# Cross-attention of a one-layer Perceiver block: transposed probabilities replaced by scores computed twice, in two layouts

**Profiler page.** One profiled execution on the slowest core, in us unless ns is written; L12 is line 12 of the kernel. 1 busy time (PEld: TensorE's weight loads), 2 busy tenths in 40 slices (PEclk: granted clock), 3 DMA queues, 4 the chain that ended last, 5 costly groups with the idle time before them and its releaser, 6 DMA issues.

```text
span 563.8 us, 11691 instructions
## 1 busy us (share of the span) xinstructions
PE 543.1 (96%) x4772; PEld 488.8 (87%) x4772; DVE 355.0 (63%) x529; ACT 264.4 (47%) x463; POOL 85.8 (15%) x91
## 2 busy tenths in 40 slices
PE   7999899999999999999999999999799999999997
PEld 6999878999978999879999876784698999999996
DVE  6545777456685547584657575467566776676643
ACT  3215567123586134683224683565545555446521
POOL 4400561000742001822000002122000000000000
PEclk8999999999999999999999999999899999999999
DMA  8689923297822497722386893040426455546200
GB/s 299 192 229 236 241 73 103 77 223 194 219 77 72 111 246 183 172 79 66 81 219 141 230 410 141 2 151 1 141 88 220 150 178 196 209 163 223 74 1 37
DMA packets 34633, 86.64 MB, mean 154 GB/s; under 512 B 5373, under 2 KB 12541, under 8 KB 30344
## 3 DMA queue, kind: packets, MB, share of 16 engines
q1 hardware_dynamic: 25322, 66.18, 39.9%
q10 hardware_dynamic: 9264, 19.79, 11.5%
HBM read 59.20 MB, written 1.59 MB: 108 GB/s over the span
## 4 chain that ended last, share of the span: by engine, by line
PE 83%; DVE 6%; DMA 3%; issue 3%; ACT 3%; SPq 1%; ACTq 1%; DVEq 0%
PE TP L577 31%; PE O L577 11%; PE TP L709 10%; PE S L577 9%; PE O L724 6%; PE S L683 5%; PE TP L583 3%; PE S L583 2%; DVE nmx L1224 2%; SPq L407 1%; PE S L848 1%; PE O L583 1%; DMA wraw<-xwT 1%; ACT c_hi L978 1%; DMA craw<-ctxT 1%
## 5 line engine op out<-in xcount | busy, mean ns | idle before, releaser
L1022 ACT ACTIVATE prob<-S,nmx 128x1024 f32<-128x1024 f32 x64 | 71.7, 1120 | 39.0 <-DVE nmx L1224 37.5
L1224 DVE TENSOR_REDUCE nmx<-S 128x1 f32<-128x1024 f32 x64 | 77.9, 1217 | 13.3 <-PE S L683 13.3
L577 PE MATMUL TP<-c_hi,w_hi 128*128 128x256 f32 x256 | 75.4, 295 | 4.8 <-DVE c_lo L1179 2.4
L577 PE MATMUL TP<-c_hi,w_lo 128*128 128x256 f32 x256 | 73.2, 286 | 0.0
L577 PE MATMUL TP<-c_lo,w_hi 128*128 128x256 f32 x256 | 73.1, 286 | 0.0
L709 PE MATMUL TP<-ident,prob 128*128 128x128 f32 x512 | 66.7, 276 | 0.0
L709 PEld LDWEIGHTS TP<-ident,prob 128*128 128x128 f32 x512 | 57.1, 140 | 9.0 <-issue 4.8
L1334 DVE TENSOR_TENSOR e_lo<-eraw,e_hi 128x2048 fp32r<-128x2048 f32 x27 | 61.7, 2285 | 3.8 <-ACT e_hi L1074 3.7
L577 PE MATMUL TP<-x_hi,e_hi 128*128 128x256 f32 x216 | 61.8, 286 | 1.4 <-DVE x_lo L1376 1.4
L1268 DVE COPY pt<-TP 128x512 f32<-128x512 f32 x64 | 43.8, 685 | 30.6 <-PE TP L709 30.1
L577 PE MATMUL TP<-x_lo,e_hi 128*128 128x256 f32 x216 | 61.5, 285 | 0.0
(11 more groups left out here) (178 smaller groups left out, 1187.8 us busy)
## 6 DMA issues: line engine op xcount, KB each, us to landing
eraw<-w SPq DMA_DIRECT2D x27, 1024.0 KB, 4.8
kst<-pt SPq DMA_DIRECT2D x192, 128.0 KB, 3.6
craw<-ctxT ACTq DMA_DIRECT2D x29, 512.0 KB, 4.4
wraw<-xwT ACTq DMA_DIRECT2D x8, 512.0 KB, 5.3
craw<-ctxT SPq DMA_DIRECT2D x3, 512.0 KB, 8.8
qst<-q_parts SPq DMA_DIRECT2D x18, 64.0 KB, 2.7
prob<-xwT SPq DMA_DIRECT2D x1, 1024.0 KB, 9.6
q_parts<-prob SPq DMA_DIRECT2D x2, 512.0 KB, 4.2
```

Source lines behind the costliest of these rows:

```text
L577: mm = nc.tensor.matmul(out_ap, l, r, start=(ic == 0 and n == 0), stop=(ic == IC - 1 and n == 2))
L1022: nc.scalar.activation(home(h), S[:, 2 * (u % 2):2 * (u % 2) + 2, :].rearrange("p n k -> p (n k)"), ACT.Exp, bias=nmx[one], accum_out=den[ ...
L1224: nc.vector.tensor_reduce(nmx[:, h // HPC, half, h % HPC:h % HPC + 1], S[:, 2 * (u % 2):2 * (u % 2) + 2, :].rearrange("p n k -> p (n k)"), ...
```

**Timings so far.**

| what | before |
|---|---|
| time, median of 3 runs (lowest to highest) | 564.94 us (564.36 to 565.54) |
| time of the profiled execution | 565.6 us |
| its span on the core | 563.8 us |
| TensorE (PE) busy | 543.1 us, 96% |
| VectorE (DVE) busy | 355.0 us, 63% |
| ScalarE (ACT) busy | 264.4 us, 47% |
| GpSimd (POOL) busy | 85.8 us, 15% |
| granted TensorE clock, mean | 0.99 |
| bytes moved by DMA | 86.64 MB |

**Computes.**

```python
def _L0_xattn_ref(x, memory, mask, wq, bq, wk, bk, wv, bv, wo, bo):
    q = _split_heads(x @ wq.T + bq) / np.sqrt(HEAD_DIM)
    k = _split_heads(memory @ wk.T + bk)
    v = _split_heads(memory @ wv.T + bv)
    logit = jnp.einsum('bhqd,bhkd->bhqk', q, k)
    logit = jnp.where(mask[:, None, None, :], -jnp.inf, logit)
    weights = jax.nn.softmax(logit, axis=-1)
    out = jnp.einsum('bhqk,bhkd->bhqd', weights, v)
    return out.transpose(0, 2, 1, 3).reshape(B, Sq, DIM) @ wo.T + bo

x = x + _L0_xattn_ref(_layernorm(x), ctx_1024, mask, ...)
x = x + _L0_attn_ref(_layernorm(x), ...)
x = x + _L0_ffn_ref(_layernorm(x), ...)
```

**Change tried.** For a stage, the scores are now computed twice. First in quads (S): four heads side by side in the four banks of `S`, 512 keys each, queries in rows, the mask added by a product with one row of ones; VectorE takes four maxima at once over all 2048 columns. The maxima are spread over all rows through TensorE (M). Then in steps (T): 128 keys in rows, four heads of 128 queries in columns; VectorE subtracts the maxima, ScalarE takes the exponential with the mask as its bias, and the result goes to the value product (P) as it is. POOL adds up the probabilities of a step over the steps (`sum_step`), and TensorE sums over the rows at the end; in the second half of the last stage TensorE sums each step. The split context of a whole batch stays in SBUF, and keys and queries stay in full float32 without stacking. The keys of stage 0 are projected ahead of its first scores, those of a later stage beside the steps of the stage ahead. Parts of the self-attention of batch 0 are placed in the last stage (`LAST`). The core of the diff:

```diff
+QUARTERS = S2 // BANK
+QUADS = OC * QUARTERS
+STEPS = OC * KT
+GROUP = BANK // T
+GROUPS = STEPS // GROUP
+PR = 8
...
+        LAST = {0: [("bias", 0)], 1: [("oproj", 0), ("ln_sums", 0)], 2: [("ln_root", 0), ("ln_rows", 0)], 3: [("xT", 0)],
+                4: [("sq", 0)], 6: [("sk", 0)]}
...
         def order(s):
+            out = []
             if s == 0:
+                out += [("K", (0, 0)), ("C", 3), ("x", 0), ("K", (0, 1)), ("C", 4), ("q", 0), ("K", (0, 2)), ("C", 5), ("q", 1),
+                        ("K", (0, 3)), ("C", 6), ("mask", 0), ("K", (0, 4)), ("C", 7), ("K", (0, 5)), ("K", (0, 6)), ("K", (0, 7))]
+            for n in range(QUADS):
+                out += [("S", n), ("V", n)]
+                if n == 0 and s > 0:
+                    out += [("sums", s - 1)]
+                if n == QUARTERS:
+                    out += [("M", 0)]
+                if s == 0 and n < 2:
+                    out += [("W", n)]
+                if s == 1:
+                    out += [("C", NCH + n)]
+            for i in range(GROUPS):
+                out += [("T", t) for t in range(i * GROUP, (i + 1) * GROUP)]
+                out += [("M", 1)] * (i == 0)
+                out += [("K", (s + 1, i))] if s + 1 < STAGES else LAST.get(i, [])
+                if i > 0:
+                    out += [("P", t) for t in range((i - 1) * GROUP, i * GROUP)]
+            out += [("P", t) for t in range(STEPS - GROUP, STEPS)]
+            return out + ([("den", 0), ("sv", 0), ("sums", s)] if s + 1 == STAGES else [])
+        turns = [(what, n if what == "K" else (s, n)) for s in range(STAGES) for what, n in order(s) if what in ("K", "V", "M")]
+        turn = {key: i for i, key in enumerate(turns)}
...
+        def sum_on_tensor(s, t):
+            return s == STAGES - 1 and t >= KT
+        def sums_before(s, t):
+            return s * STEPS + min(t, KT if s == STAGES - 1 else STEPS)
...
+            def sum_step(s, t):
+                o, kt = t // KT, t % KT
+                pool.wait_ge(step_exp, s * STEPS + t + 1)
+                if kt == 0:
+                    if s > 0:
+                        pool.wait_ge(den_mm, s)
+                    i = nc.gpsimd.tensor_copy(acc[:, o, :], pt[:, t % PR, :])
+                else:
+                    pool.wait_ge(step_sum, sums_before(s, t))
+                    i = nc.gpsimd.tensor_tensor(acc[:, o, :], acc[:, o, :], pt[:, t % PR, :], ALU.add)
+                i.then_inc(step_sum, 1)
...
+            def quad(s, n):
+                o, r = n // QUARTERS, n % QUARTERS
+                oc, cols = heads(s, o)
+                keys = slice(r * BANK, (r + 1) * BANK)
+                if n == 0:
+                    pe.wait_ge(mask_rows_in, HPC * 16 * (s // 2 + 1))
                     if s == 0:
+                        pe.wait_ge(consts, 4)
                         pe.wait_ge(xT_out, B)
+                        pe.wait_ge(q_made, 2)
+                        pe.wait_ge(mask_cols_out, 1)
                     else:
+                        pe.wait_ge(step_sub, s * STEPS)
                 else:
+                    pe.wait_ge(quad_max, s * QUADS + n)
+                wait_turn(pe, "K", s, 2 * r + 1)
+                for g in range(HPC):
+                    row = slice(g * HD, g * HD + 1)
+                    nc.tensor.matmul(S[:, g, :], ones[row, :], mask_rows[row, keys], start=True, stop=False)
+                for g in range(HPC):
+                    rows = slice(g * HD, (g + 1) * HD)
+                    mm = nc.tensor.matmul(S[:, g, :], q_all[rows, oc, cols], kT[rows, s % 2, o, keys],
+                                          start=False, stop=True)
+                mm.then_inc(quad_mm, 1)
+            def spread_maxima(s, o):
+                pe.wait_ge(nm_made, s * OC + o + 1)
+                wait_bank("M", s, o)
+                for g in range(HPC):
+                    mm = nc.tensor.transpose(turn_bank("M", s, o)[:, g * T:(g + 1) * T],
+                                             nm[:, o, g:g + 1].to_broadcast([P, P]), ident[:, :])
+                mm.then_inc(bank_mm, 1)
+            def step_scores(s, t):
+                o, kt = t // KT, t % KT
+                oc, cols = heads(s, o)
+                if t == 0:
+                    pe.wait_ge(quad_max, (s + 1) * QUADS)
+                elif t % GROUP == 0:
+                    pe.wait_ge(step_sub, s * STEPS + t)
+                at = t % GROUP * T
+                for g in range(HPC):
+                    rows = slice(g * HD, (g + 1) * HD)
+                    mm = nc.tensor.matmul(S[:, g, at:at + T], kT[rows, s % 2, o, kt * P:(kt + 1) * P],
+                                          q_all[rows, oc, cols], start=True, stop=True)
+                mm.then_inc(step_mm, 1)
+            def sums(s, o):
+                for g in range(HPC):
+                    mm = nc.tensor.matmul(sums_of(s)[g * HD:(g + 1) * HD, o * T:(o + 1) * T], f32(ones[:, 0:HD]),
+                                          acc[:, o, g * T:(g + 1) * T], start=True, stop=True)
+                return mm
+            def times_v(s, t):
+                o, kt = t // KT, t % KT
+                pe.wait_ge(step_exp, s * STEPS + t + 1)
+                if t == 0:
+                    wait_turn(pe, "V", s, NCH - 1)
+                    if s > 0:
+                        pe.wait_ge(o_read, s)
+                for g in range(HPC):
+                    mm = nc.tensor.matmul(O[g * HD:(g + 1) * HD, o * T:(o + 1) * T], v[:, kt, o * HPC + g, :],
+                                          pt_of(t)[:, g, :], start=(kt == 0), stop=(kt == KT - 1))
+                if sum_on_tensor(s, t):
+                    if kt == 0:
+                        pe.wait_ge(xT_out, B + 1)
+                    for g in range(HPC):
+                        mm = nc.tensor.matmul(sums_of(s)[g * HD:(g + 1) * HD, o * T:(o + 1) * T], f32(ones[:, 0:HD]),
+                                              pt_of(t)[:, g, :], start=(kt == 0), stop=(kt == KT - 1))
+                mm.then_inc(step_pv, 1)
...
+            def keys_out(s, c):
+                at = turn["K", (s, c)]
+                act.wait_ge(bank_mm, at + 1)
+                if at == 0:
+                    act.wait_ge(bias_in, 32)
+                for o in range(OC):
+                    oc, _cols = heads(s, o)
+                    i = nc.scalar.activation(kT[:, s % 2, o, c * CK:(c + 1) * CK], turn_bank("K", s, c)[:, o * CK:(o + 1) * CK],
+                                             ACT.Identity, bias=bias_x[:, 1, oc:oc + 1])
+                i.then_inc(bank_out, 1)
+            def values_out(s, c):
+                act.wait_ge(bank_mm, turn["V", (s, c)] + 1)
+                nc.scalar.copy(v[:, 2 * c:2 * c + 2, :, :],
+                               turn_bank("V", s, c).rearrange("p (k h d) -> p k h d", k=2, h=HS)).then_inc(bank_out, 1)
+            def maxima_out(s, o):
+                act.wait_ge(bank_mm, turn["M", (s, o)] + 1)
+                nc.scalar.copy(nm_rep[:, o, :], turn_bank("M", s, o)).then_inc(bank_out, 1)
+            def step_exps(s, t):
+                act.wait_ge(step_sub, s * STEPS + t + 1)
+                if s == 0 and t == 0:
+                    act.wait_ge(mask_cols_out, 1)
+                nc.scalar.activation(pt[:, t % PR, :], pt[:, t % PR, :], ACT.Exp,
+                                     bias=mask_cols[:, s // 2, t % KT:t % KT + 1]).then_inc(step_exp, 1)
...
+            def maximum(s, n):
+                o, r = n // QUARTERS, n % QUARTERS
+                dve.wait_ge(quad_mm, s * QUADS + n + 1)
+                nc.vector.tensor_reduce(nmx[:, o, r, :], S[:, :, :], AX.X, ALU.max, negate=True).then_inc(quad_max, 1)
+                if r == QUARTERS - 1:
+                    dve.wait_ge(quad_max, s * QUADS + n + 1)
+                    nc.vector.tensor_reduce(nm[:, o, :], nmx[:, o].rearrange("p r g -> p g r"), AX.X, ALU.min).then_inc(nm_made, 1)
+            def subtract(s, t):
+                o, kt = t // KT, t % KT
+                dve.wait_ge(step_mm, s * STEPS + (t // GROUP + 1) * GROUP)
+                if kt == 0:
+                    wait_turn(dve, "M", s, o)
+                if s * STEPS + t >= PR:
+                    dve.wait_ge(step_pv, s * STEPS + t - PR + 1)
+                    dve.wait_ge(step_sum, sums_before(s, t - PR + 1))
+                at = t % GROUP * T
+                nc.vector.tensor_tensor(pt_of(t), S[:, :, at:at + T], nm_rep[:, o, :].rearrange("p (g t) -> p g t", g=HPC),
+                                        ALU.add).then_inc(step_sub, 1)
+            def outputs(s):
+                b = s // 2
+                dve.wait_ge(den_mm, s + 1)
+                nc.vector.reciprocal(rden[:, :], sums_of(s)).then_inc(den_out, 1)
+                dve.wait_ge(den_out, s + 1)
+                nc.vector.tensor_tensor(onorm[:, :], O[:, 0:OC * T], rden[:, :], ALU.mult).then_inc(o_read, 1)
+                dve.wait_ge(o_read, s + 1)
                 for o in range(OC):
```

(232 more changed lines are left out.)

601 lines of the change are left out of this document (129 added, 472 removed), and 3 rows, old and new, of the table out.

**After the run.** Slower: a run takes 3.8% more time than it did.

The changed kernel took 586.57 us (584.60 to 588.09) against 565.24 us for the kernel before: 1.0375 times as long, 95% interval 1.0337 to 1.0413. The profiled execution took 588.09 us with a span of 586.3 us and a mean granted clock of 0.967 (before: 565.6, 563.8 and 0.990). DMA moved 48.40 MB instead of 86.64.

What follows compares the result with a forecast made beforehand. TensorE was taken to bound every cross-attention stage. From 564.9 us, about 25 us won by the end of attention and perhaps 12 us by projecting batch 0 early, with 5 us returned for new waits, gave 532 us, between 510 and 564.

Steps and rivals of the forecast that it cites:

- where I had 33: Three cross-attention stages: about 11 us won in each, some 33 us in all.
- That TensorE bounds a stage, and that the projections stay: Cross-attention stages, 81.0 us apart before: TensorE works nearly throughout; the change keeps 16 projection chunks, 46 us a stage.
- A quad of first scores (four heads, 512 keys) costs about 0.7 us if four instructions run at once: First scores on TensorE: twelve instructions of 512 columns cost about 0.7 us a quad, 5.6 us a stage.
- A projection chunk of 256 context rows costs 2.89 us: Projections in a stage: each chunk keeps its 2.89 us, 16 of them taking 46 us.
- The second scores cost 8.8 us a stage: Second scores on TensorE: 256 instructions with 32 rows, 34 ns each for 128 columns, cost 8.8 us.
- Value products 7.5 us: Value products of a stage: they stay, at 1.88 us for 64 instructions, 7.5 us.
- My sum was 69: TensorE's work in a stage: 46 + 7.5 + 8.8 + 5.6 + 1 = 69 us, taken as 70 us.
- VectorE and POOL keep up, POOL just level: Beside TensorE's 4.9 us a step group: VectorE's subtractions 2.7 us, POOL 4.8 us and some waiting.
- The last stage wins less: Last cross-attention stage: with no projection under its steps it wins less than the about 11 us of other stages.
- The first stage loses a little: First cross-attention stage: all key chunks now precede the first scores, so it loses a little; no separate size given.
- Projecting batch 0 inside the last stage saves perhaps 12 us: Self-attention projections of batch 0, moved into the last cross-attention stage: perhaps 12 us more saved.
- The slower end that I named: First scores of 512 columns not overlapping: quads 2.5 us, 32 lose 58 us, kernel 590 us; slower had chance 0.17.

**Why the prediction was wrong.**

I forecast 532 us and a gain; the kernel took 586.6 us. The main cause has two halves. First, TensorE, which bounds a full stage, has nearly as much to do as before (77.6 us busy in a stage, 79.9 before), so three stages won 2.9 us where I had 33. Second, the last stage's steps have no projection beside them, and what was moved there did not fit between them: up to the second output projection the kernel is 27.9 us later. Two runs size the parts of this: with the last stage's key projections taken from beside the steps of the stage ahead, so that one more stage is bare, the kernel took 17.4 us more; with three quarters of the moved products (output projection, queries, keys and values of batch 0) left out it took 10.6 us less.

Point by point:

- *That TensorE bounds a stage, and that the projections stay*: right. In the steps TensorE stood still for nothing (41.0 of 41.0 us), and of a stage of 79.5 us it stood for about 2.
- *A quad of first scores (four heads, 512 keys) costs about 0.7 us if four instructions run at once*: the step that failed in the stage's sum. A quad cost 1.29 us, so eight a stage are 10.3 us and not 5.6. The overlap was nearly as forecast, the price of one instruction was not. My 0.7 us is what the 60 ns for 128 columns of a projection give when four run at once, and a projection's operands are rounded. The scores are in full float32, and an instruction of 512 columns in float32 takes 0.43 us over the whole array (eight in 3.44 us), where a rounded one takes 0.24 us (24 in 5.66 us). The row of the self-attention that I had, 32 float32 score instructions of 128 columns in 1.10 us, has as many columns as a quad's eight of 512, and these took 1.07 us with the mask's four products left out (6.0 us less for the kernel). Counted by columns it would have given the price.
- *A projection chunk of 256 context rows costs 2.89 us*: a term was missing. Behind products that use a quarter of the array the same chunk takes 3.06 us and not 2.87, fifteen times a stage: 3 us. Cutting chunks in two, with value products between the halves, made each step group 0.19 us longer.
- *The second scores cost 8.8 us a stage*: right, eight times 1.10 us. *Value products 7.5 us*: 8.1.
- With 48.8 us for sixteen chunks, 10.3, 8.8 and 8.1 us the stage holds 76.0 us of products; spreading maxima, sums and some 2 us of standing at the stage's border make it 79.5 us in the first and third period. The second took 81.2 us, with the granted clock at half for about 3 us. My sum was 69, and 70 us with waits.
- *VectorE and POOL keep up, POOL just level*: nearly right. POOL took 1284 ns a step and about 1.43 us with its gaps, 45.7 us a stage, where TensorE took 41.4 us for the eight step groups. It stands in the chain for 31 us, but with its sums cut to 8 of 512 columns the kernel took only 3.7 us less.
- *The last stage wins less*: this step had the wrong size and hid the second half of the cause. Without chunks beside them, scores wait for subtractions and subtractions for scores: a stage made bare took 37.4 us for 16.9 us of products, 14.1 us of it standing and about 6 us products slowed by a lower clock. Before, the end of the last stage was dense, with 6.0 us from its last value product to the start of the second output projection.
- *The first stage loses a little*: by the traces it did not. At its first step, 81.0 us into the kernel, all of the first stage is done but 16.9 us of products, which makes 97.9 us; before, the first stage ended at 101.1 us. So the loss at the edges lies at the end: 56.9 us from the last stage's first step to the second output projection.
- *Projecting batch 0 inside the last stage saves perhaps 12 us*: the other step that failed. The stretch behind became 3.8 us shorter, though 10.8 us of products left it; part of the rest is the second output projection, 6.75 us instead of 3.70 at half the clock. The pieces, 14.6 us at full clock, mostly add to the last stage: its later step groups are dense, and its early ones come before the weights, which land at 330.5 us. Placing the pieces two groups later won 0.9 us; the wait moved and did not go away.
- The granted clock, which I had not counted, fell from 2.4 to 1.2 GHz near 326, 343 and 377 us, in the last stretch, as windows of 1 us show. Before the first two falls TensorE had stood for 2.0 and 1.6 us and then worked for about 1.2 us, before the third it had stood for 2.8 us. Output projections took 6.58 and 6.75 us instead of 3.4 and 3.7. With the engine kept at work in the gaps the kernel took 3.4 us less.
- The slower end that I named, quads of 2.5 us and 590 us, gave nearly the time, but by luck: the quads did overlap, and with 0.6 us too little for each of 32 they are 19 of the 55 us between forecast and time.

What stays open: the 2.9 us and 30.8 us are differences of one trace each. No run put batch 0 back behind the attention, and none computed the first scores from rounded operands, so the price of float32 rests on rows of the traces.

**What to carry to other kernels.**

When an engine bounds a stage, price every new instruction on it by a row of its own type, and scale by columns: the price of a rounded product, divided by four, made a float32 quad 0.7 us, where a row of float32 scores gave 1.1 us for its scores alone and the run showed 1.07. Ask what each stage has beside it when it is the last one: work that was pipelined across stages leaves the last stage bare, and the price there (20 us of 37 here, some 6 of them by the clock) does not show in the stage's sum. Work moved into a stretch fills it only where its operands have landed and the engine would stand; and a share of the chain of waits is no gain, as 31 us of POOL were worth 3.7.

**What the runs showed of the hardware.**

A product in full float32 shows as two instructions (an output projection of four products is eight), and each takes 0.43 us for 512 columns (eight in 3.44 us) where one of rounded operands takes 236 ns (24 in the experts' 5.66 us). A float32 product thus cost about 3.6 times a rounded one.

Four row groups of 32 rows side by side made float32 instructions over three times as fast: the eight score instructions of 512 columns without the mask went at 134 ns, against 0.43 us over the whole array, a factor of 3.2; those of 128 columns at 34 ns, against 118 ns (32 in 3.77 us), a factor of 3.4. The Trainium skill, "TensorE: Matmul & The Clock Gate", Part 3 (measured speedup), gives 3.07 times for four row tiles of 512 columns; this case's 3.2 agrees within 5%.

Passing from products in quarters of the array to products over the whole array cost 0.19 us, as long as a weight load of the whole array in the trace (193 ns); that the load is the reason is not shown. The Trainium skill, on the same page, says in Part 3 that a weight load overlaps running products only if its row group differs. Inside a chunk the trace shows otherwise: loads of the whole array, 0.19 us each, start every 0.12 us beside running products, and the measurement decides here.
